# Reordering VectorE's softmax and statistics work inside the first graph-attention layer

## The edit

On VectorE the statistics of the group after next (`moments`, both halves) move to chunk 2, ahead of its scan (before: one half at chunk 3, the other at chunk 5). The next group's softmax is cut in three: logits and running maximum behind the scan of chunk 2 (before: 3), the running sum behind chunk 3 (before: 4), and the division (a new function `softmax_divide`, split off `softmax_sum`) behind chunk 4 (before: with the sum at 4). TensorE computes the logits at chunk 2 instead of 3. ScalarE copies the logits at chunk 2 and exponentiates at chunk 3, normalises the group after next at chunks 4 and 5 (before: half at chunk 4, half at chunk 0 of the next group), puts the ELU of the chunk before first in each chunk, and the second eviction of a chunk last.

```diff
--- before.py
+++ after.py
@@ -846,6 +846,7 @@
             logit_copy(0)
             normalise(1, 1, 0)
             exps(0)
+            normalise(1, 1, 1)
             for kk in range(KC):
                 ins = act.activation(s["w2s"][:, 0, kk, :], s["wraw"][:, kk, :], ACT.Copy)
             ins.then_inc(w2_hi, 1)
@@ -853,28 +854,26 @@
             def body(g, w, nxt, chain):
                 first = isinstance(g, int) and g == 0
                 for m in range(6):
+                    if not (first and m == 0):
+                        elu(g if m else g - 1, (m - 1) % 6)
                     if nxt and m < 2:
-                        if m == 0:
-                            normalise(g + 1, 1 - w, 1)
                         high(g + 1, 1 - w, 2 * m)
                     if m == 0:
                         ab_copy(g, w)
-                    if not (first and m == 0):
-                        elu(g if m else g - 1, (m - 1) % 6)
-                    if nxt and m < 2:
-                        high(g + 1, 1 - w, 2 * m + 1)
+                    if nxt and m == 2:
+                        logit_copy(g + 1)
                     if nxt and m == 3:
-                        logit_copy(g + 1)
+                        exps(g + 1)
                     if m >= 2:
                         rows_copy(g, m - 2)
                     elif not first:
                         rows_copy(g - 1, m + 4)
                         if m == 1:
                             logit2_copy(g - 1)
-                    if nxt and m == 3:
-                        exps(g + 1)
-                    if chain and m == 4:
-                        normalise(g + 2, w, 0)
+                    if nxt and m < 2:
+                        high(g + 1, 1 - w, 2 * m + 1)
+                    if chain and m >= 4:
+                        normalise(g + 2, w, m - 4)
 
             groups(act, body)
             elu(EG - 1, 5)
@@ -930,6 +929,8 @@
                 dve.wait_ge(chain_done, STEPS * G + 5)
                 dve.tensor_scalar(rcp, run_sum[:, 1:GE + 1], 1e-16, None, ALU.add)
                 dve.tensor_tensor(expo[:, 0, :], expo[:, 0, :], run_sum[:, 0:GE], ALU.mult).then_inc(chain_done, 1)
+
+            def softmax_divide(G):
                 dve.wait_ge(chain_done, STEPS * G + 6)
                 dve.tensor_copy(run_sum[:, 0:1], run_sum[:, GE:GE + 1])
                 dve.reciprocal(rcp, rcp).then_inc(rz, 1)
@@ -973,22 +974,24 @@
             softmax_max(0, 0)
             moments(1, 1, 1)
             softmax_sum(0)
+            softmax_divide(0)
 
             def body(g, w, nxt, chain):
                 for m in range(6):
                     if nxt and m < 2:
                         low(g + 1, 1 - w, 2 * m)
-                    if chain and m == 3:
+                    if chain and m == 2:
                         moments(g + 2, w, 0)
-                    if chain and m == 5:
                         moments(g + 2, w, 1)
                     scan_chunk(g, w, m)
                     if nxt and m < 2:
                         low(g + 1, 1 - w, 2 * m + 1)
+                    if nxt and m == 2:
+                        softmax_max(g + 1, 1 - w)
                     if nxt and m == 3:
-                        softmax_max(g + 1, 1 - w)
+                        softmax_sum(g + 1)
                     if nxt and m == 4:
-                        softmax_sum(g + 1)
+                        softmax_divide(g + 1)
 
             groups(dve, body)
             join(EG - 1, 5)
```

## What the kernel has to compute

```python
h = (x @ W).reshape(n, heads, out_c)
al_s = jnp.einsum('nhc,hc->nh', h, a_src)
al_d = jnp.einsum('nhc,hc->nh', h, a_dst)
e = jax.nn.leaky_relu(al_s[src] + al_d[dst], NEG_SLOPE)
m = jax.ops.segment_max(e, dst, num_segments=n)
ex = jnp.exp(e - m[dst])
z = jax.ops.segment_sum(ex, dst, num_segments=n)
alpha = ex / (z[dst] + 1e-16)
msg = h[src] * alpha[:, :, None]
out = jax.ops.segment_sum(msg, dst, num_segments=n)
...
h = jax.nn.elu(out + bias)
```

## The kernel as it stood

| what | value |
|---|---|
| time, median of three runs | 1886.91 us (1880.24 to 1892.49) |
| the profiled execution, its time | 1880.87 us |
| the profiled execution, its span | 1878.7 us |
| TensorE matmul busy over the span | 1699.1 us (90%) |
| VectorE busy over the span | 1051.4 us (56%) |
| ScalarE busy over the span | 662.1 us (35%) |
| from 474 to 523 us, inside the first layer: TensorE matmul busy | 45.13 us of 49.00 |
| the same stretch: VectorE busy | 32.69 us |
| the same stretch: ScalarE busy | 21.21 us |
| the same stretch: granted TensorE clock | 0.90 of full |

### Profiler output for the unedited kernel

One profiled execution on the slowest core, in us unless ns is written; L12 is line 12 of the kernel. 1 busy time (PEld: TensorE's weight loads), 2 busy tenths in 40 slices (PEclk: granted clock), 3 DMA queues, 4 the chain that ended last, 5 costly groups with the idle time before them and its releaser, 6 DMA issues. The chain is left out here.

```text
span 1878.7 us, 26858 instructions
## 1 busy us (share of the span) xinstructions
PE 1699.1 (90%) x9004; PEld 1465.1 (78%) x9004; DVE 1051.4 (56%) x2245; ACT 662.1 (35%) x1133; POOL 656.5 (35%) x788
## 2 busy tenths in 40 slices
PE   7999688899999999539999996899999999999999
PEld 7999675677776777429999996688888888888888
DVE  3236126766766766246757562556565665565563
ACT  2444434344444443223222220424334334233241
POOL 4113264643344420134322301343343443433430
PEclk9999758998889889759999998799999999999999
DMA  9223121322222211253232314253443533534431
GB/s 244 70 63 89 34 69 46 69 63 68 68 62 68 63 35 34 67 113 96 91 111 81 113 59 139 67 175 101 156 145 109 168 125 118 183 101 137 165 101 68
DMA packets 110335, 184.84 MB, mean 98 GB/s; under 512 B 38542, under 2 KB 69580, under 8 KB 110142
## 3 DMA queue, kind: packets, MB, share of 16 engines
q1 hardware_dynamic: 89150, 105.09, 17.8%
q0 software_dynamic: 21120, 78.91, 15.0%
HBM read 120.74 MB, written 63.21 MB: 98 GB/s over the span
## 5 line engine op out<-in xcount | busy, mean ns | idle before, releaser
L1876 PE MATMUL f_p_row<-w1s,f_hs 128*128 128x384 f32 x1440 | 286.6, 338 | 0.0
L1029 PE MATMUL a_p_h<-a_xt,w1s 128*128 128x512 f32 x1080 | 283.1, 413 | 0.0
L1430 PE MATMUL b_p_row<-w2s,b_xt 128*128 128x384 f32 x1440 | 273.5, 346 | 0.0
L1860 PE MATMUL f_p_h<-f_xt,w1s 128*128 128x512 f32 x1080 | 269.2, 396 | 0.0
L1430 PEld LDWEIGHTS b_p_row<-w2s,b_xt 128*128 128x128 f32 x1440 | 257.0, 194 | 0.3
L1876 PEld LDWEIGHTS f_p_row<-w1s,f_hs 128*128 128x128 f32 x1440 | 252.1, 188 | 0.0
L1029 PEld LDWEIGHTS a_p_h<-a_xt,w1s 128*128 128x128 f32 x1080 | 206.3, 198 | 43.4 <-issue 2.2
L1860 PEld LDWEIGHTS f_p_h<-f_xt,w1s 128*128 128x128 f32 x1080 | 198.6, 188 | 42.7 <-issue 0.3
L1587 POOL DMA_INDIRECT wraw<-layer,f_stage x80 | 77.6, 970 | 234.4 <-PE f_p_t L1824 231.8
L1712 DVE TENSOR_TENSOR f_xt<-f_p_t,f_xt 128x384 fp32r<-128x384 f32 x160 | 88.6, 554 | 110.8 <-ACT f_xt L1625 110.5
L1599 POOL TENSOR_TENSOR f_x<-f_x,wraw 128x768 f32<-128x768 f32 x76 | 138.6, 1834 | 22.1 <-DMA f_x<-in_x_dram 21.5
(11 more groups left out here) (294 smaller groups left out, 2892.5 us busy)
## 6 DMA issues: line engine op xcount, KB each, us to landing
f_x<-in_x_dram SPq DMA_DIRECT2D x80, 384.0 KB, 5.4
out_dram<-f_res SPq DMA_DIRECT2D x80, 384.0 KB, 5.7
layer<-a_rows SPq DMA_DIRECT2D x60, 256.0 KB, 3.0
layer<-b_rows SPq DMA_DIRECT2D x40, 384.0 KB, 2.6
o_key<-in_dst_dram SPq DMA_DIRECT2D x1, 2500.0 KB, 18.1
o_w1raw<-in_L_gnn_W_dram SPq DMA_DIRECT2D x1, 2304.0 KB, 9.8
wraw<-in_L_gnn_W_dram SPq DMA_DIRECT2D x8, 288.0 KB, 30.5
wraw<-in_L_ffn_w_dram SPq DMA_DIRECT2D x16, 144.0 KB, 8.5
```

Source lines behind the costliest of these rows:

```text
L1029: mm = pe.matmul(out, lhs(x), rhs(y), start=start and i == 0, stop=stop and i == 2, skip_group_check=True)
L1430: mm = pe.matmul(ROW[u % 4][:, 0:HALF], xt[:, w, x, kk, t * P:(t + 1) * P], w2s[:, y, kk, h * HALF:(h + 1) * HALF], start=kk == 0 and i == ...
L1860: mm = pe.matmul(H[(w + m) % 2][:], s["f1"][:, x, kk, m * P:(m + 1) * P], xt[:, w, y, kk, :], start=kk == 0 and i == 0, stop=kk == KC - 1 ...
L1876: mm = pe.matmul(ROW[u % 3][:, 0:HALF], hs[:, x, m, t * P:(t + 1) * P], s["f2"][:, y, m, cols], start=False, stop=m == FC - 1 and i == 2, ...
```

## Expected

TensorE was taken to bound the first layer except at group boundaries; about 7 us back at each of eight, 56 us, perhaps 2 more at the last, 1 lost at the start, took 1886.9 to about 1830; predicted 1832 us, range 1821 to 1856.

## Timing with the edit

Run time went down by 2.9%.

The kernel after took 1829.07 us, the median of four runs (1823.26 to 1838.12), against 1888.0 us before (1880.24 to 1892.49; four runs, of which the first three gave the 1886.91 us that the prediction starts from). The ratio is 0.9708, with a 95% interval of 0.9671 to 0.9746: the change made the kernel about 3% faster. The profiled execution had a span of 1827.7 us against 1878.7, that is 51.0 us less.

The account below looks back on a forecast made before the run.

Parts of the forecast that it names:

- What a boundary loses: TensorE between two groups, first layer: 3.87 us waits plus 1.89, 0.92, some 0.77 us at low clock, about 7.45 us.
- That all three waits come from VectorE's list: Group boundary: TensorE's waits for weights (0.99 us), joined chunk (1.58) and eviction (1.30) all stem from VectorE's order of work.
- some 3 us had been forecast: Group boundary after the change: the input of the softmax weights' copy is ready some 3 us early.
- What is left of the loss: Group boundary after the change: only some 0.5 us of waiting, at tight evictions, stays; about 7 us comes back.
- The sum: First layer: eight boundaries give 56 us, the last perhaps 2 more, the start may lose 1; about 1830 us.
- The strongest way to the other side: Earlier logits await the last eviction: 3 us waits, 5 us more half-speed per group, near 1895 us; chance of slower 0.03.

Follow-up runs that it names:

- the first test: Kernel after with the statistics and the second normalising put back late, softmax still split: 1879.1 us, ratio 0.9969 to the kernel before.

## Afterwards

### Why the prediction was right in the total, and where one term missed

**Main cause.** The kernel became faster because TensorE no longer waits for VectorE at the boundary between two groups of 512 edges. Over seven such groups TensorE's idle time fell from 29.05 to 1.56 us, and its busy time for the same products by 13.57 us, since its clock stands at half for a shorter time behind the boundary (3.4 us a group, by the granted clock in short stretches, against 6.8 to 10.2). A group went from 50.4 to 44.5 us, and eight groups make 48.1 of the 51.0 us between the two profiled spans. The larger part is the early statistics: alone on the kernel before they gave 3.9 us a group and the kernel took 1860.95 us. The split softmax alone gave 1.6 us a group and 1863.41 us. That the two kernel times lie so close, though the groups do not, is in part because the early statistics alone made the first group 7.0 us longer. Putting ScalarE's order of before back into the changed kernel left it at 1829.65 us against 1829.07, so that order is worth nothing here.

**What a boundary loses.** The forecast was 7.45 us: 3.87 us of waits and the rest half-speed work. With the copy of the softmax weights moved half a chunk earlier in the changed kernel, TensorE waits 0.13 us a group, its granted clock is 1.00 over all seven groups and a group takes 42.9 us; the kernel before took 50.4, that is 7.5 us more. This step held. At the one boundary that the sum was read from, it left out the store step's four transposes, 1.09 us against 0.64 at full clock.

**That all three waits come from VectorE's list.** It held. With only the softmax split, the wait for the weights went and the wait for the eviction stayed, up to 3.7 us, with ScalarE's normalising 8.19 us idle for the late statistics. With only the statistics moved, the wait for the weights stayed at 0.97 us and those for the eviction went. The waits for the joined chunk went almost wholly with either part alone. In the changed kernel the weights are ready 3.9 us before TensorE wants them; some 3 us had been forecast.

**What is left of the loss.** This is the step that failed. The prediction left 0.5 us of waiting at a boundary and put the half-speed work that stays at nothing, as it tied the low clock to the waits: "After these waits its clock is down". The waits did shrink, to 0.22 us a group. But the clock still fell to half for about 3.4 us in each group, behind a row of small steps (the copy of the weights, the eight two-column products and four transposes of the store step, the next group's six transposes), with TensorE busy throughout; nine products then took 3.55 instead of 2.30 us. What is left is 44.5 - 42.9 = 1.6 us a group, not 0.5, so a boundary gave back 5.9 us and not 7. Moving the copy between dense products, and nothing else, kept the clock up in all seven groups, so the order of TensorE's own steps matters; that kernel took 1822.68 us, with runs that overlap those of the changed kernel. What in the row brings the clock down stays open: one group, in the run with ScalarE's order put back, kept it up with the whole row in place.

**The sum.** Eight boundaries were to give 56 us and gave 48.1; the last group was to give 2 and gave 1.5; the start was to cost 1 and cost 0.9. That is 57 forecast and 48.7 measured within the layer. That the median nevertheless fell by 59 us, to within 3 us of the 1832 forecast, is partly luck: the traces explain 51.0 us, 2.4 of which lie ahead of the layer; the profiled execution before, at 1880.87 us, was 7.1 us under its median, and the runs of either kernel spread over 12 to 15 us.

**The strongest way to the other side.** The kernel would have become slower if the logits, one chunk earlier, had waited 3 us for the last eviction in every group and brought the clock down. They waited once in the whole layer, 0.8 us, ahead of the seven groups.

### What to carry to other kernels

When the busiest engine waits only at a seam of the loop, read what the engine that it waits for does just before: moving that work under a stretch where it waits anyway, here the statistics under the logits, gave the wait back and cost nothing in the groups that repeat. Look at the first group apart: there the same move, made alone, cost 7.0 us. Test each part of a bundle on both ends, taken from the new kernel and added alone to the old one: here the first test mixed the missing part with a new order that only suits the whole. And price TensorE's clock apart from its waits: look at the granted clock in stretches of 1 us after the waits are gone, and try dense products between steps of small ones, which here saved 1.6 us a group.

### What the runs showed of the hardware that was not expected

The granted clock of TensorE fell from 2.4 to 1.2 GHz without any idle time, behind a row of small work (copy of the weights, store step, six transposes), and nine products then took 3.55 instead of 2.30 us. It stayed at 2.4 GHz when the copy and the store step were parted by nine dense products, and in the last group of the changed kernel, where the six transposes are missing. With ScalarE's order put back it also stayed there in one of seven groups with the whole row, and in others fell already within the store step, so no single step is shown to be the cause.

GpSimd slowed VectorE in the first group. In the kernel before with the early statistics alone, the first group took 51.5 us against 44.5 before. Early statistics let GpSimd begin its splitting of the second layer's weights earlier, at 324.29 instead of 341.23 us, and it then lay on top of the softmax. The timeline, with start, duration, engine and line:

```profile
324.29 13.97 POOL L716 TENSOR_TENSOR w2s<-wraw,w2s 128x768 fp32r<-128x768 f32 x6
...
327.10 0.67 DVE L945 TENSOR_TENSOR a_msg<-a_p_h,a_ab 128x512 f32<-128x512 f32 x1
...
331.09 2.84 DVE L951 TENSOR_TENSOR_SCAN a_agg<-a_ab,a_agg,a_msg 128x512 f32<-128x512 f32 x1
...
333.85 2.79 DVE L927 TENSOR_TENSOR_SCAN a_run_sum<-a_expo,a_run_sum 8x512 f32<-8x512 f32 x1
...
336.67 1.87 DVE L930 TENSOR_SCALAR a_run_max<-a_run_sum 8x512 f32<-8x512 f32 x1
...
343.96 2.07 PE L1043 MATMUL a_p_ex<-a_expo,headmap 8*128 8x512 f32 x2 [6.38 <-DVE a_expo L936]
```

The scans took 2.84 and 2.79 us instead of the 1.28 and 1.25 of the kernel before, and the addition of a constant 1.87 instead of 0.42, while the multiply that reads one operand from PSUM stayed at 0.67; TensorE then waited 6.38 us for the weights. In the kernel after, the splitting began at 324.32 us, but the split softmax had less left to do at that point, and the first group took 45.4 us. The Trainium skill, "SBUF — State Buffer", section "Who interferes with whom", says that a VectorE instruction with two inputs in SBUF contends with a GpSimd instruction that reads SBUF, and that the second to start blocks. The trace agrees for the scans and the multiply: the scans with two SBUF inputs took 2.8 us, and the multiply with one did not change. Two inputs are not the whole account, though: the addition of a constant has one and slowed as well, and in the kernel after the division's last multiply, with two, took its usual 1.21 us amid the splitting. Which instruction started first was not read off.
